# Unit loads in three parts between the near stores, first expert layers and score tiles ahead of the gelus, combination from unit 12 on

### Which function is being tuned?

```python
xn = layernorm(x)                                   # x: [8, 512, 128]
q, k = rotary(xn @ w_q.T) / sqrt(8), rotary(xn @ w_k.T)
s = q @ k.T + einsum(q, rel[clip(j - i, -32, 32) + 32])   # causal mask on s
a = softmax(s)
ctx = a @ v + einsum(a, rel[clip(j - i, -32, 32) + 32])
attn = ctx @ w_o.T
P = softmax(xn @ Wg)                                # [4096, 8], top 2 kept and normalised
ffn = sum_e P_e * (gelu(xn @ W1[e] + b1[e]) @ W2[e] + b2[e])
out = x + attn + ffn
```

### Which lines change?

The load of a unit is cut into three items (q parts, k parts, bias) at tiles 8, 10 and 14 of the unit before it instead of one at tile 0. The stores of the projections get items of their own (SK, SQ, SB) at later tiles, and the value projection comes before that of q. The exponential gets an item of its own (E) behind the fill of the scores (S). A burst starts with three first layers and the score tile of its place, then comes the next place's score tile, then the gelus and second layers, and only then the exponentials of both places; bursts come every 11 tiles instead of 13. The combination runs for all eight batches from tile 6 of unit 12 on, every 12 tiles. The product with the values comes three places behind the transposes instead of one. The copy of the row-sum factors out of PSUM goes from VectorE to ScalarE.

```diff
 NW = 4
-FFN_AT, FFN_STEP = 3 * NK + 6, 13
+LV = 3
+FFN_AT, FFN_STEP = 3 * NK + 6, 11
+XC_AT, XC_STEP = 12 * NK + 6, 12
...
-    return [f"{n}{b}" for n in ("k", "ks", "q", "qs", "v")] + ([("LX", b + 1)] if b < B - 1 else []) + [f"qr{NI * b + i}" for i in range(NI)]
+    names = [f"k{b}", f"ks{b}", f"v{b}", None, None, None, f"q{b}", f"qs{b}"] + ([("LX", b + 1)] if b < B - 1 else []) + [None, None]
+    return names + [f"qr{NI * b + i}" for i in range(NI)]
...
-    def gate(c):
-        its.extend([("L", c), ("M", f"xT{c}"), ("D", f"xT{c}"), ("GT", c)])
-
-    def burst(q):
-        blocks = range(4 * q, min(4 * q + 4, NBLK))
+    def burst_start(q):
         if held:
             its.append(("D", held.pop()))
         its.append(("FR", q))
-        for n in blocks:
-            its.append(("M", f"h{n}"))
-            if n > 4 * q:
-                its.append(("M", f"y{n - 1}"))
-            its.append(("D", f"h{n}"))
-            if n > 4 * q:
-                its.append(("D", f"y{n - 1}"))
-                if n - 1 + NW < NBLK:
-                    its.append(("FL", n - 1 + NW))
-        if q + 1 < NQ:
-            both(f"fT{q + 1}")
-            if q + 2 < NQ:
-                its.append(("FX", q + 2))
-        its.extend([("M", f"y{blocks[-1]}"), ("D", f"y{blocks[-1]}")])
-        if blocks[-1] + NW < NBLK:
-            its.append(("FL", blocks[-1] + NW))
-
-    gate(0)
+        its.extend([("M", f"h{n}") for n in range(4 * q, min(4 * q + 3, NBLK))])
+
+    def burst(q):
+        n = 4 * q
+        order = [("D", "h", 0), ("M", "y", 0), ("D", "h", 1), ("M", "h", 3), ("D", "h", 2), ("M", "y", 1), ("D", "y", 0), ("D", "h", 3),
+                 ("M", "y", 2), ("D", "y", 1), ("M", "fT", 1), ("M", "y", 3), ("D", "fT", 1), ("D", "y", 2), ("D", "y", 3)]
+        for what, head, i in order:
+            if head == "fT":
+                if q + 1 < NQ:
+                    its.append((what, f"fT{q + 1}"))
+            elif n + i < NBLK:
+                its.append((what, f"{head}{n + i}"))
+                if what == "D" and head == "y" and n + i + NW < NBLK:
+                    its.append(("FL", n + i + NW))
+
...
+    bursts = {}
+    for q in range(NQ):
+        p = FFN_AT + FFN_STEP * q
+        bursts[p + (p % NK == 10)] = q
     last = NK * U
-    for p in range(last + LT + 2):
+    late = []
+    for p in range(last + LT + LV + 1):
         u, k = divmod(p, NK)
+        if p in bursts:
+            burst_start(bursts[p])
         if p < last:
             its.append(("S", u, k))
-            for Q in range(4):
-                if k == ENDS[Q] - 1:
-                    its.append(("NS", u, Q))
+            late.append(("E", u, k))
+        if p - 1 in bursts:
+            burst(bursts[p - 1])
+        if p not in bursts:
+            its.extend(late)
+            for x, u_, k_ in late:
+                for Q in range(4):
+                    if k_ == ENDS[Q] - 1:
+                        its.append(("NS", u_, Q))
+            late = []
         if LT <= p < last + LT:
             its.append(("T", *divmod(p - LT, NK)))
-        if p > LT:
-            u_, k_ = divmod(p - LT - 1, NK)
+        if p >= LT + LV:
+            u_, k_ = divmod(p - LT - LV, NK)
             if k_ + 1 in ENDS:
                 its.append(("PV", u_, ENDS.index(k_ + 1)))
+        for at, x in [d for d in due if d[0] == p]:
+            its.append(x)
         if p >= last:
             continue
-        if k == 0 and 0 < u < U - 1:
-            its.append(("LS", u + 1))
...
+        if u and k in (8, 10, 14) and u < U - 1:
+            its.append(("LS", 3 * (u + 1) + (8, 10, 14).index(k)))
...
+                due.extend([(p + 8, ("SK", b)), (p + 18, ("SQ", b)), (p + 20, ("SB", b))])
...
-        if p in bursts:
-            burst(bursts[p])
-        if p > NK * 13 + 4 and (p - NK * 13) % 10 == 5 and (p - NK * 13) // 10 < B - 2:
-            its.append(("XC", (p - NK * 13) // 10))
-        step()
-    flush()
-    its.extend([("XC", B - 2), ("XB", B - 1), ("XC", B - 1), ("RS", U - 1), ("BD", U - 1), ("RV", U - 1)])
+        if p - 6 in bursts and bursts[p - 6] + 2 < NQ:
+            its.append(("FX", bursts[p - 6] + 2))
+        if p >= XC_AT and (p - XC_AT) % XC_STEP == 0 and (p - XC_AT) // XC_STEP < B:
+            b = (p - XC_AT) // XC_STEP
+            its.extend(([("XB", b)] if b == B - 1 else []) + [("XC", b)])
+        if p not in bursts:
+            step()
+    its.extend([("RS", U - 1), ("BD", U - 1), ("RV", U - 1)])
     both(f"rs{U - 1}", f"o{B - 1}")
     return its
 
...
-            def load_unit(u):
+            def load_unit(u, what):
                 b, hb = divmod(u, 2)
                 i = u % SLOTS
                 after(sp, s_filled, NK * (u - 1))
-                sp.wait_ge(parts_out[1], 16 * (b + 1))
-                src = part_q[b % 2].rearrange("r d (a h g) t -> (r d) a h g t", a=A, h=2)[:, :, hb].rearrange("p a g t -> p a (g t)")
-                row = qst[i][:, :, :]
...
+                else:
+                    sp.wait_ge(bias_out, 32 * (b + 1))
+                    for a in range(A):
+                        sp.dma_start(bias_s[u % 2][C * a:C * a + C].rearrange("p w g -> p (w g)"), bias_rows(u % 2, a)).then_inc(bias_in[u % 2], 16)
...
+                    n = turns[f"qs{b - 1}"]
+                    sp.wait_ge(m_filled[n % NM], n // NM + 1)
...
+                    elif head == "rs":
+                        after(act, z_ready, n // 2)
+                        nc.scalar.activation(cn_s[n % 2][:, :], m[:, :], ACT.Copy).then_inc(rb_ready, 1)
+                        act.wait_ge(rb_ready, n + 1)
...
-                        after(act, y_ready, n - 1)
+                        if n > 1:
+                            wait_filled(act, f"y{n - 2}")
...
-                elif x_[0] == "S":
+                elif x_[0] == "E":
```

More of the change, by code:

```diff
@@ L51, in projections @@
 def projections(b):
-    return [f"{n}{b}" for n in ("k", "ks", "q", "qs", "v")] + ([("LX", b + 1)] if b < B - 1 else []) + [f"qr{NI * b + i}" for i in range(NI)]
+    names = [f"k{b}", f"ks{b}", f"v{b}", None, None, None, f"q{b}", f"qs{b}"] + ([("LX", b + 1)] if b < B - 1 else []) + [None, None]
+    return names + [f"qr{NI * b + i}" for i in range(NI)]
 def schedule():
-    its, side, held = [], [], []
+    its, side, held, due = [], [], [], []
     def step():
@@ L68, in step @@
                 held.append(x)
-    def flush():
-        while side or held:
-            step()
     def both(*names):
         its.extend([y for n in names for y in (("M", n), ("D", n))])
-    def gate(c):
-        its.extend([("L", c), ("M", f"xT{c}"), ("D", f"xT{c}"), ("GT", c)])
-    def burst(q):
-        blocks = range(4 * q, min(4 * q + 4, NBLK))
+    def burst_start(q):
         if held:
@@ L103, in schedule @@
+    its.extend([("L", 0), ("M", "xT0"), ("D", "xT0"), ("GT", 0)])
     both("k0", "ks0")
+    its.append(("SK", 0))
     its.append(("L", 1))
     both("q0", "qs0")
+    its.append(("SQ", 0))
     its.append(("L", 2))
-    its.append(("M", "v0"))
-    its.append(("D", "v0"))
+    both("v0")
     both("qr0", "qr1", "qr2", "qr3")
-    its.extend([("LS", 0), ("VZ", 0), ("VZ", 1)])
+    its.extend([("SB", 0), ("LS", 0), ("LS", 1), ("LS", 2), ("VZ", 0), ("VZ", 1)])
     for c in range(1, B):
         its.extend(([("L", c)] if c > 2 else []) + [("M", f"xT{c}"), ("D", f"xT{c}"), ("GT", c)])
-    its.extend([("LS", 1), ("LX", 1), ("Z",)])
+    its.extend([("LS", 3), ("LS", 4), ("LS", 5), ("LX", 1), ("Z",)])
@@ L114, in schedule @@
     route = {1: 0, 3: 1, 5: 2, 7: 3, 9: 4, 11: 5}
-    bursts = {FFN_AT + FFN_STEP * q: q for q in range(NQ)}
+    bursts = {}
+    for q in range(NQ):
+        p = FFN_AT + FFN_STEP * q
+        bursts[p + (p % NK == 10)] = q
     last = NK * U
-    for p in range(last + LT + 2):
+    late = []
+    for p in range(last + LT + LV + 1):
         u, k = divmod(p, NK)
+        if p in bursts:
+            burst_start(bursts[p])
         if p < last:
             its.append(("S", u, k))
-            for Q in range(4):
-                if k == ENDS[Q] - 1:
-                    its.append(("NS", u, Q))
+            late.append(("E", u, k))
[8 more added lines that the diff above has]
+            late = []
@@ L134, in schedule @@
-        if k == 3 and u:
+        if u and k in (8, 10, 14) and u < U - 1:
+            its.append(("LS", 3 * (u + 1) + (8, 10, 14).index(k)))
+        if k == 6 and u:
             its.append(("RS", u - 1))
-        if k == 5 and 0 < u < U - 1:
+        if k == 7 and 0 < u < U - 1:
             its.append(("VZ", u + 1))
         if k == 4 and u % 2 == 0:
+            b = u // 2 + 1
             if u:
-                side.append(("XB", u // 2 - 1))
-            if u < U - 2:
-                side.extend(projections(u // 2 + 1))
+                side.append(("XB", b - 2))
+            if b < B:
+                side.extend(projections(b))
+                due.extend([(p + 8, ("SK", b)), (p + 18, ("SQ", b)), (p + 20, ("SB", b))])
```

(41 more changed lines are left out.)

### What did one profiled run look like?

The page is one execution under the profiler, slowest core; times in us unless marked ns, Lnnn a source line. Parts: engine busy times, 40 slices in busy tenths (PEclk is TensorE's granted clock), DMA queues, the critical chain, the costliest instruction groups (busy, mean ns, idle before and its releaser), DMA issues. The chain is left out here.

```text
span 1070.5 us, 25537 instructions
## 1 busy us (share of the span) xinstructions
PE 659.1 (62%) x10380; PEld 479.7 (45%) x10380; DVE 530.7 (50%) x1215; ACT 435.4 (41%) x1394; POOL 327.4 (31%) x321
## 2 busy tenths in 40 slices
PE   3546655247784774868777776887388672516551
PEld 1433423025553653737565565666265451314330
DVE  2447764136551653455445555455455362627553
ACT  0221532115563544545456355556355351314330
POOL 2604577440123221141212421251011415224402
PEclk9658878568897997788968889799879885758766
DMA  7585471584756465564937557484724546273531
GB/s 227 130 213 200 122 174 54 144 203 122 158 112 143 131 150 124 119 145 131 181 103 125 148 149 173 104 201 142 149 80 99 127 109 150 63 143 101 112 58 49
DMA packets 206532, 143.61 MB, mean 134 GB/s; under 512 B 142992, under 2 KB 181008, under 8 KB 204112
## 3 DMA queue, kind: packets, MB, share of 16 engines
q1 hardware_dynamic: 196640, 110.17, 44.0%
q0 software_dynamic: 9776, 31.81, 10.6%
HBM read 90.82 MB, written 53.28 MB: 135 GB/s over the span
## 5 line engine op out<-in xcount | busy, mean ns | idle before, releaser
L608 ACT ACTIVATE P<-S,nmax 128x160 f32<-128x160 f32 (+15 forms) x512 | 246.1, 486 | 480.7 <-DVE nmax L738 193.8
L934 PE MATMUL S<-kst,qst 72*32 72x32 bf16 (+15 forms) x2048 | 155.1, 316 | 160.2 <-ACT P L608 157.4
L759 DVE STREAM_TRANSPOSE PT<-P 128x320 f32<-128x320 f32 (+11 forms) x384 | 206.8, 539 | 74.1 <-ACT P L608 74.1
L942 PE MATMUL S<-bias_s,id_s 128*32 128x64 f32 (+1 forms) x3072 | 192.9, 327 | 0.0
L934 PEld LDWEIGHTS S<-kst,qst 72*32 72x32 bf16 x2048 | 65.1, 105 | 252.4 <-ACT P L608 208.5
L538 POOL DMA_INDIRECT ffn<-in_w1x,widx x71 | 67.6, 952 | 339.2 <-DVE ffn L819 334.4
L738 DVE TENSOR_REDUCE nmax<-S 128x1 f32<-128x288 f32 (+7 forms) x256 | 140.2, 548 | 52.9 <-PE S L942 50.7
L957 PE MATMUL CX<-PT,vz 128*32 128x128 f32 (+3 forms) x2560 | 108.6, 330 | 82.3 <-DVE PT L759 82.3
L957 PEld LDWEIGHTS CX<-PT,vz 128*32 128x32 f32 x2560 | 93.5, 143 | 108.6 <-DVE PT L759 104.1
L915 PE MATMUL M<-w_s,ffn 128*128 x568 | 90.5, 310 | 79.4 <-ACT ffn L587 39.0
L915 PEld LDWEIGHTS M<-w_s,ffn 128*128 128x128 f32 x568 | 80.5, 219 | 87.0 <-issue 87.0
(11 more groups left out here) (122 smaller groups left out, 626.2 us busy)
## 6 DMA issues: line engine op xcount, KB each, us to landing
bias_s<-bias_d SPq DMA_DIRECT2D x64, 264.0 KB, 8.6
near_d<-P SPq DMA_DIRECT2D x128, 128.0 KB
qst<-part_q SPq DMA_DIRECT2D x48, 192.0 KB
kst<-part_k SPq DMA_DIRECT2D x48, 192.0 KB
bias_d<-qr_s SPq DMA_DIRECT2D x16, 528.0 KB
band<-near_d SPq DMA_DIRECT2D x64, 128.0 KB
xg_d<-band SPq DMA_DIRECT2D x9, 512.0 KB, 12.4
ffn<-xg_d SPq DMA_DIRECT2D x18, 256.0 KB, 5.1
```

Source lines behind the costliest of these rows:

```text
L608: ins = nc.scalar.activation(P[Q % 2][:, base:base + n], S[s % NS][:, 256 * o:256 * o + n], ACT.Exp, bias=nmax[:, s % NS, g:g + 1], accum_ ...
L759: nc.vector.transpose(dst, src).then_inc(t_done, 1)
L934: mm(m[C * a:C * a + C, 256 * o:256 * o + n], qst[i][0:KS, 2 * a + g, C * j:C * j + C], kst[i][0:KS, 2 * a + g, 0:n], start=(o == 0), stop ...
L942: last = mm(dst, id_s[:, C * a:C * a + C], near, start=False, stop=True, skip_group_check=True)
```

### How long did it take before?

| quantity | value |
|---|---|
| median of 3 executions | 1069.59 us (1068.93 to 1077.88) |
| the profiled execution | 1072.33 us, span 1070.5 us |
| granted TensorE clock, mean | 0.794 |
| TensorE matmuls busy | 659.1 us (62%) |
| VectorE busy | 530.7 us (50%) |
| ScalarE busy | 435.4 us (41%), of which gelus 80.9 us in 284 instructions |
| GpSimd busy | 327.4 us (31%) |
| DMA | 143.61 MB, mean 134 GB/s |

### Faster or slower?

New time over old: 0.8836, so faster.

The changed kernel takes 947.12 us (median of 4 executions, 946.0 to 951.96), the kernel before 1072.39 us in the same comparison. The ratio is 0.8836, with a 95% interval of 0.8783 to 0.889: 125 us less. The forecast was 950 us.

A forecast was written before the change was run, and what follows sets the result against it. Bound: each score tile's chain through TensorE, VectorE and ScalarE, held up most by the store queue. Terms 75 + 54 + 17 + 25 = 171 us, counted at 0.7 as 120 us, gave 950 us, between 905 and 1005.

The forecast's parts named there:

- The near stores: ScalarE's waits for near stores at tile 8, behind the unit load: about 75 of 101 us expected back.
- The instance that it was read from: Behind one unit load's ten DMAs, two near stores issue in 8.41 us; the exponential at tile 8 then stands 12.60 us.
- The burst's order: First layers ahead of the gelus, score tiles ahead of the return: some 3 us less in each of 18 bursts, 54 us.
- The combination: Starting it at unit 12 takes about 17 us from the tail and perhaps 25 us from VectorE's load waits.
- The 0.7 for waits that are not additive: Waits overlap with other engines' queues, closer bursts and load traffic, so 0.7 of the 171 us counts: 120 us.
- The wait in unit 1: ScalarE's 31.1 us near-store wait in unit 1, where the queue waits for the scatters, should stay.
- The danger that it named: Load late for next scores, or queue wait moved: 15 units lose 12 us each, 1080 us; chance of slower 0.03.

### Why the forecast came out, and where its terms did not

The main cause of the 125 us is the place of the unit load in SyncE's queue. In the kernel before, ten DMAs with 2.2 MB stood directly ahead of near stores that free ScalarE's buffer four tiles later. With the load put back at tile 0 and all else as changed, the kernel took 1064.59 us instead of 947.12; with it whole at tile 8, 951.35 us. So moving it behind the second group's store (of tiles 4 to 7) gives the gain, and cutting it into three adds nothing that can be measured. The landings show how: from the end of their issue to their last landing the first group's stores (of tiles 0 to 3, whose buffer tile 8 needs) took, in units 1 to 13, 7.5 to 15.7 us before, 7.7 to 15.6 us with only the load put back, and 2.2 to 4.8 us in the changed kernel.

The gain is not a sum of parts. Moving the load alone gives 52 us, the other parts alone 6 us, and all together 124 us (against the 1070.8 us of the kernel before in that comparison): 66 us come only when both are there.

The forecast was 950 us for a measured 947.12. That it came within 3 us is luck, since its terms missed on both sides:

- **The near stores were forecast at 75 us back**, from 101 us of waits that the rows showed (all but the one in unit 1 and those before 200 us). Of these 101 us 13 are left; the total of 144.1 us fell by only 76.5, because the wait in unit 1 grew. The worth in time depends on what else is there: 52 us where the load alone is moved, 117 us where it is the last part to be put in.
- **The instance that it was read from was misread in part.** The forecast put a wait of 12.60 us at tile 8 down to two stores whose issue took 8.41 us. Those are the second group's, needed at tile 16. Tile 8 waited for the first group's pair, issued in 1.17 us and landed 10.4 us later, behind the load. That the load caused the wait was right; it acted by a late landing, not by a slow issue.
- **The burst's order was forecast at 54 us**, 3 us in each of 18 bursts. Put back alone, it cost 27 us. From one table load to the end of the next a burst fell from 10.6 to 9.6 us and not to the 7.1 us that its table loads and gelus add up to. First layers ahead of the gelus did end the wait for them (50.3 us before, 0.2 after), but another wait took its place: 39.7 us for the second layer of two blocks before, which frees the buffer that the gelus write.
- **The combination was forecast at 42 us**, 17 in the tail and 25 in the stream. Put back alone, it cost 6 us, which is not clear of the spread. The tail was sized about rightly (15.9 us), but with all eight combinations in the stream the last unit ended 10.4 us later than with six; this the forecast did not count.
- **The 0.7 for waits that are not additive** was the step that failed in kind. It said that the parts take from each other. Against the load the opposite holds: all the other parts together are worth 6 us with the load at tile 0 (1070.8 to 1064.59 us) and 72 us with it moved (1019.0 to 947.12 us). While the store is the last thing to come, earlier scores and shorter bursts only lengthen the wait for it: it rose from 144.1 to 160.7 us as the waits for maxima fell by 21.6.
- **The wait in unit 1 was to stay at 31.1 us.** It grew to 44.9. It ends with the scatters, behind which SyncE issues again at 197 us before and at 200 us after, whatever comes ahead of them; the tiles merely reached it sooner.
- **The danger that it named**, a load that lands too late for the next unit's first scores, did not come: the only wait of the scores for a part of the load was 2.3 us.
- **What the forecast left out** is perhaps 30 us. Put back one at a time, the order of the burst costs 27, the combination 6, and the spacing of 11 instead of 13 tiles about 9 (tried with the old combination; the intervals just overlap); of 72 us this leaves 30, a rough figure, as parts put back singly need not add up. It belongs to parts that were not tried by themselves: the later stores of the projections, the values' product three places behind, the row-sum copy on ScalarE. SyncE waited 69.5 us for the projections before, 100.8 us where only the load was moved, and 20.9 us in the changed kernel, which points to the stores but does not show it.

ScalarE's two waits for the score tiles (for near stores and for maxima), in the profiles of all eight kernels:

| kernel | waits for near stores | waits for maxima | sum | median time |
|---|---|---|---|---|
| before | 144.1 | 331.1 | 475.2 | 1070.8 |
| only the load moved | 44.8 | 372.1 | 416.9 | 1019.0 |
| all but the load | 160.7 | 309.5 | 470.2 | 1064.59 |
| all but the order of the burst | 64.3 | 297.6 | 361.9 | 974.13 |
| all but the combination | 67.8 | 266.5 | 334.3 | 952.87 |
| all but the combination and the spacing | 75.2 | 272.0 | 347.2 | 961.75 |
| all, the load whole at tile 8 | 68.2 | 282.1 | 350.3 | 951.35 |
| all | 67.6 | 279.8 | 347.4 | 947.12 |

For the load this account closes: against the kernel before, the sum falls by 58, 5 and 128 us with only the load moved, with all but the load, and with all, and the time by 52, 6 and 124. For small differences it does not. With the old combination the sum is 13.1 us lower than in the changed kernel and the time 6 us longer, as the tail, 15.9 us longer there, is not in the sum; with the old order of the burst the sum is 14.5 us higher and the time 27 us, as the burst itself is not in it either. VectorE's wait for second layers follows the time less well: 154.1 against 61.5 us for those 27 us.

The granted TensorE clock accounts for little of it. It was 0.774 with the load put back and 0.823 in the changed kernel, but the matmuls were busy for 644.4 and 633.5 us, 10.9 us of the 117.

The Trainium skill, page "DMA: Bandwidth & Descriptors", section "Queues, rings and completion order", says that SyncE owns one queue row and that on each DMA engine descriptors are consumed in ring order. The traces agree: in the fifth unit the store behind the whole load landed last at 336.37 us, 1 us after the last landing of the load, and held the exponential for 12.60 us; with the load moved there was no such wait.

### What carries over to other kernels?

Where stores that free a buffer and bulk loads share one queue, look for how many tiles later each store is needed, and put the load where the store behind it has the longest time; here that was the place behind the second group's store, and it moved no byte. Look for the landing of the store that is waited for, not for the longest issue near it. Do this before anything that speeds up the producers: here all else was worth 6 us until it was done, and 72 us then. Compare kernels by the sum of the waits of the engine through which every tile passes, rather than by a single wait's line, and count the tail and the stretches in which that engine does other work beside it.

### What did the runs show of the hardware?

- One issue of a near store took SyncE 0.508 us in the median and up to 6.55 us in the kernel before, and up to 8.996 us with all but the load changed. In the changed kernel the longest was 6.077 us, in the first unit, and from unit 2 on 2.9 us. So an issue itself can be held when much is queued ahead, and what stands behind it in program order with it. The two views of the near stores (duration ns min/median/max), of before and of the run with all but the load:

```profile
L451 SPq DMA_DIRECT2D near_d<-P x128: 359/508/6550, 76.6 to 1035.0; - x128
```

```profile
L468 SPq DMA_DIRECT2D near_d<-P x128: 359/508/8996, 76.1 to 1042.0; - x128
```

- The mean granted TensorE clock was higher in the kernels in which TensorE was busy for more of the span: 0.774 at 61% with all but the load changed, 0.794 at 62% before, 0.801 at 64% with the load moved alone, and 0.817 to 0.827 at 66 to 67% in the other five kernels. It did not follow the time: the kernel with all but the load was 6 us faster than the one before, at a lower clock. Nor does the clock alone account for the matmuls' busy time: the same 10,380 matmuls took 644.4 us at 0.774 and 659.1 us at 0.794.
- A switch of ScalarE's table cost its 1.28 us and nothing beside: in one burst of the changed kernel the second table load starts at 366.54 us, and the exponential behind it at 367.84 us, 0.02 us after the end of the load. The Trainium skill, page "ScalarE: Activation LUTs", section "What ACT_TABLE_LOAD costs", has 1.283 us for the load, with which the trace agrees, and 1.38 us more for a drain, which no row here shows; the measurement decides.
